# Two neighbouring pairs in one GpSimd product, and another order of loads, in the scan of a four-layer image kernel

## The chip, the cores and the metric

The kernel runs on one core of a Trainium2 chip. The metric is the time of one execution on the device, in microseconds. Before the change it is 32391.9 us, the median of 3 runs (32361.2 to 32406.12).

## The reference, cut to what matters

Eight images of 192 channels and 64 x 64 points pass through four layers. Layers 0 and 2 each hold a selective scan over the 4096 points in four directions k (by rows, by columns, and both backwards), with 16 states per channel. It is this recurrence that the change touches:

```
x_dbl = einsum('kdc,bkcl->bkdl', x_proj_w, xs)          # xs: x by rows, by columns, and both reversed
dts, Bs, Cs = x_dbl[:, :, :R], x_dbl[:, :, R:R + N], x_dbl[:, :, R + N:]
dt = softplus(einsum('kcr,bkrl->bkcl', dt_proj_w, dts) + dt_proj_b)
h = h * exp(dt_t * A) + (dt_t * x_t) * B_t               # for each of 4096 points, 192 channels, N = 16 states
y_t = sum over n of h[n] * C_t[n]                        # then the four directions are added up
```

The rest (layer norms, 1x1 and 3x3 convolutions, gates, a window layer) is the same in both kernels.

## The kernel before, in words

`scan_layer` runs 16 times, twice for each image. It cuts a direction of 4096 points into 4 chunks of TS = 1024, so it has NSTEP = 16 steps, each with one direction k and one chunk. The 192 channels stand as two halves h of 96 (HC). A step has NP = 12 pairs, pairs 0 to 5 for h = 0 and 6 to 11 for h = 1. A tile of 128 partitions holds 32 channels times 4 states, and a pair is two such tiles (8 states): pair r of a half takes the channels PAIR_Q[r] of (0, 1, 2, 2, 0, 1) and the states PAIR_N[r] of (0, 0, 0, 1, 1, 1). So pairs 0, 1, 2 share one set of states and pairs 3, 4, 5 the other. P counts pairs over the whole scan.

A pair goes through these operations:
- u = (dt\*x) \* B, 128x2048: on VectorE (L704) for pairs 0, 1, 4, 5 of a half, where ScalarE first copies dt\*x to PSUM (`copy_dx`, L634), and on GpSimd (`make_u`, L750) for pairs 2 and 3.
- the decays exp(dt\*A) on ScalarE, two of 128x1024 to PSUM (`decays`, L649), and the two scans on VectorE (`make_h`, L721). A decay waits until the scan two before it has ended.
- ScalarE keeps the last point of the states (`keep_last`, L658), which raises the semaphore `carried`.
- GpSimd multiplies the states by C in place (`times_c`, L758), which raises `hc_made`.
- TensorE sums over the states (`sum_states`, L563) into the two banks of y. When the sixth pair is summed, ScalarE adds the chunk to ys (`store_y`, L664), and TensorE first copies ys into the banks for the next half (L557).

The states live in a ring of RING = 6 slots, one per pair, and slot P % 6 is taken again when the pair before it there has been summed. What a step needs is made during the steps before it: TensorE projects (`project`, L547) a half chunk of the next step at pair 1 and one of the step after it at pair 7. ScalarE copies these (`copy_z`, L607) and does the softplus (L619) at pair 6. GpSimd multiplies dt by x (`times_x`, L738), once for each half. SyncE replicates dt (`load_dt`, L458) and dt\*x (`load_dx`, L471) over the states, sends B and C to HBM (`store_rows`, L449) and loads them back replicated (`load_b` and `load_c`, both L478).

All orders are written out by hand. Each engine goes through its list in the order of the code and waits in place. For ScalarE that is, in each pair P:

```
                    decays(2 * P + 2)
                    if r == 1 and P >= 6:
                        store_y(P // 6 - 1)
                    if r in (5, 2, 3, 4):
                        copy_dx(P + 2)
                    keep_last(P)
                    decays(2 * P + 3)
```

so `store_y` stands in the second pair of the next half. TensorE at pair P sums pair P - 2, and at p == 7 and p == 1 the projection stands ahead of that sum, which is then the sum of the sixth pair. SyncE's list also waits in place, for each load until what it overwrites has been read.

Of the kernel before, what the change touches and what calls it, by code (L numbers as in the profile page):

```python
# [15 lines left out]
ALU = mybir.AluOpType  # L16
# [13 lines left out]
TS = 1024  # L30
# [32 lines left out]
def semaphores(nc, stack, names):  # L63

    names = names.split()
    return namedtuple("Semaphores", names)(*[stack.enter_context(nc.semaphore(n)) for n in names])
# [271 lines left out]
def scan_layer(nc, t, rank, w_bc, w_bias, w_rank, w_alog, cols):  # L338
# [9 lines left out]
    NSTEP, NP = K * NCS, 12  # L348
    LAST = NSTEP * NP
    RING, DT_SLOTS = 6, 4  # L350
    cv = Carver(t.arena)
    ring = cv.take(128, RING * 2 * TS).rearrange("p (r u t) -> p r u t", r=RING, u=2)
    b_rep = cv.take(128, 4 * TS).rearrange("p (g t) -> p g t", g=4)
    c_rep = cv.take(128, 4 * TS).rearrange("p (g t) -> p g t", g=4)
# [50 lines left out]
    def vector_pairs(P):  # L405
        s, p, h, r = pair_of_step(P)
        return 8 * s + 4 * h + VEC_BEFORE[r]
# [6 lines left out]
    def last_pair(g):  # L414
        return 6 * (g // 3) + LAST_OF[g % 3]
# [7 lines left out]
    with ExitStack() as stack:  # L423
        S = semaphores(nc, stack, "weights a_exp a_ready wz_made wz_ready z_made z_copied rows_stored dt_made dx_made "
                       "d_copied u_vector u_pool decay h_made carried hc_made summed y_out")
# [5 lines left out]
        with nc.Block() as block:  # L431
            @block.sync
            def _(sp):
                sp.dma_start(ranks, w_rank.rearrange("p (w k c) -> p w k c", w=2, k=K)).then_inc(S.weights, 16)
                for k in range(K):
                    sp.dma_start(wz[:, k, :, HC:128], w_bc[:, 64 * k:64 * k + 64].rearrange("p (h m) -> p h m", h=2))\
                      .then_inc(S.weights, 16)
                sp.dma_start(bias, w_bias.rearrange("p (k o) -> p k o", k=K)).then_inc(S.weights, 16)
                sp.dma_start(neg_a, w_alog).then_inc(S.weights, 16)

                def store_rows(s):
                    if s >= NSTEP:
                        return
                    sp.wait_ge(S.z_copied, 4 * s + 4)
                    if s >= 2:
                        for n in range(2):
                            sp.wait_ge(b_loaded[n], 32 * (s - 1))
                            sp.wait_ge(c_loaded[n], 32 * (s - 1))
                    sp.dma_start(t.rows_scratch[s % 2], zbuf[HC:128, 0, :]).then_inc(S.rows_stored, 16)  # L449

                def load_dt(g):
                    if g >= 6 * NSTEP:
                        return
                    s, h, q = g // 6, g // 3 % 2, g % 3
                    sp.wait_ge(S.dt_made, s + 1)
                    if g >= DT_SLOTS:
                        sp.wait_ge(S.decay, 2 * last_pair(freed[g - DT_SLOTS]) + 2)
                    sp.dma_start(dt_rep[:, dt_slot[g], :], dt[32 * q:32 * q + 32, h, :].unsqueeze(1).broadcast_to([32, 4, TS]))\  # L458
                      .then_inc(dt_loaded[dt_slot[g]], 16)

                def load_dx(g):
                    if g >= 6 * NSTEP:
                        return
                    s, h, q = g // 6, g // 3 % 2, g % 3
                    sp.wait_ge(S.dx_made, 2 * s + h + 1)
                    if g >= 3:
                        if ON_VECTOR[LAST_OF[q]]:
                            sp.wait_ge(S.d_copied, vector_pairs(last_pair(g - 3)) + 1)
                        else:
                            sp.wait_ge(S.u_pool, pool_pairs(last_pair(g - 3)) + 1)  # L470
                    sp.dma_start(dx_rep[:, q, :], dx[32 * q:32 * q + 32, h, :].unsqueeze(1).broadcast_to([32, 4, TS]))\  # L471
                      .then_inc(dx_loaded[q], 16)

                def load_rows(s, rep, first, n, loaded):
                    sp.wait_ge(S.rows_stored, 16 * (s + 1))
                    for g in range(2 * n, 2 * n + 2):
                        rows = t.rows_scratch[s % 2, first + 4 * g:first + 4 * g + 4, :]
                        sp.dma_start(rep[:, g, :], rows.partition_broadcast(32)).then_inc(loaded, 16)  # L478

                def load_b(s, n):  # L480
                    if s >= NSTEP:
                        return
                    if s:
                        last = NP * (s - 1) + (8, 11)[n] + 1
                        sp.wait_ge(S.u_vector, vector_pairs(last))
                        sp.wait_ge(S.u_pool, pool_pairs(last))
                    load_rows(s, b_rep, 0, n, b_loaded[n])

                def load_c(s, n):
                    if s >= NSTEP:  # L490
                        return
                    if s:
                        sp.wait_ge(S.hc_made, NP * (s - 1) + (8, 11)[n] + 1)
                    load_rows(s, c_rep, NS, n, c_loaded[n])

                store_rows(0)
                load_dt(0)
                load_b(0, 0)
                load_dx(0)
                load_dx(1)  # L500
                load_dt(1)
                load_dx(2)
                load_dt(2)
                load_c(0, 0)
                load_b(0, 1)
                load_dt(3)
                for s in range(NSTEP):
                    load_c(s, 1)
                    load_dx(6 * s + 5)
                    load_dt(6 * s + 4)  # L510
                    load_dx(6 * s + 3)
                    store_rows(s + 1)
                    load_dt(6 * s + 5)
                    load_dx(6 * s + 4)
                    load_dt(6 * s + 6)
                    load_b(s + 1, 0)
                    load_dx(6 * s + 8)
                    load_dt(6 * s + 7)
                    load_dx(6 * s + 6)
                    load_c(s + 1, 0)  # L520
                    load_dt(6 * s + 8)
                    load_dx(6 * s + 7)
                    load_b(s + 1, 1)
                    load_dt(6 * s + 9)

# [205 lines left out]
            @block.gpsimd  # L731
            def _(pool):
                def times_x(s, h):
                    pool.wait_ge(S.dt_made, s + 1)
                    if s:
                        for q in range(3):
                            pool.wait_ge(dx_loaded[q], 16 * (2 * (s - 1) + h + 1))
                    pool.tensor_tensor(as_rows(dx[:, h, :]), as_rows(dt[:, h, :]), px(xs[:, h, :], s), ALU.mult)\  # L738
                        .then_inc(S.dx_made, 1)

                def make_u(P):
                    if P >= LAST:
                        return
                    s, p, h, r = pair_of_step(P)
                    n = PAIR_N[r]
                    pool.wait_ge(dx_loaded[PAIR_Q[r]], 16 * (P // 6 + 1))
                    pool.wait_ge(b_loaded[n], 32 * (s + 1))
                    if P >= RING:
                        pool.wait_ge(S.summed, P - RING + 1)
                    pool.tensor_tensor(ring[:, P % RING], dx_rep[:, PAIR_Q[r], :].unsqueeze(1).broadcast_to([128, 2, TS]),  # L750
                                       b_rep[:, 2 * n:2 * n + 2, :], ALU.mult).then_inc(S.u_pool, 1)

                def times_c(P):
                    s, p, h, r = pair_of_step(P)
                    n = PAIR_N[r]
                    pool.wait_ge(c_loaded[n], 32 * (s + 1))
                    pool.wait_ge(S.carried, P + 1)
                    pool.tensor_tensor(ring[:, P % RING], ring[:, P % RING], c_rep[:, 2 * n:2 * n + 2, :], ALU.mult)\  # L758
                        .then_inc(S.hc_made, 1)

                for h in range(2):
                    times_x(0, h)
                make_u(2)
                for P in range(LAST):
                    s, p, h, r = pair_of_step(P)
                    if P:
                        times_c(P - 1)
                    if r in (0, 5):
                        make_u(P + 3)
                    if p in (7, 8) and s + 1 < NSTEP:  # L770
                        times_x(s + 1, p - 7)
                times_c(LAST - 1)
        for s in (*dt_loaded, *dx_loaded, *b_loaded, *c_loaded):
            nc.gpsimd.sem_clear(s)
        end_phase(nc, S)
# [842 lines left out]
```

## Time and profile before

| | |
|---|---|
| median of 3 runs | 32391.9 us |
| profiled execution | 32355.67 us |
| its span | 32353.9 us |
| VectorE (DVE) busy | 24363.5 us, 75% |
| TensorE (PE) busy | 22059.0 us, 68% |
| GpSimd (POOL) busy | 20770.9 us, 64% |
| ScalarE (ACT) busy | 14451.6 us, 45% |
| mean granted clock of TensorE | 0.802 |

The busy shares are means over stages that differ: the scans fill two thirds of the span, and in other layers GpSimd does little. In the rows further down, a line of a timeline gives the start in the span, the duration, the engine, the line of the program, the operation, what it writes and reads, the shape, and in brackets how long the engine was idle before it and what released it. Successive equal instructions are merged (x3), and "SPq" is the queue of SyncE that issues DMAs. A matmul in fp32 stands there as two.

### The profile page before, as it was taken

The numbers are of one execution on the slowest core, as the hardware profiler recorded it, in microseconds if no ns is written. First come the engines' busy times: TensorE is split into PE (matmuls) and PEld (weight loads), VectorE is DVE, ScalarE is ACT, GpSimd is POOL, SyncE is SP. The second block draws the span as 40 slices with busy tenths as digits, with TensorE's granted clock in tenths as the row PEclk, the third lists the DMA queues.
The fourth block names the chain that finished last, engine by engine and source line by source line (L and its number), as shares of the span: only waits on it lengthen the run. The fifth ranks groups of instructions, "written<-read, shape, count | busy, mean of one in ns | idle before, by whom it ended". The sixth has DMA issues, their size and how long they took to land. (4 is left out here: it accounts for less than half of the span.)

```text
span 32353.9 us, 157017 instructions
## 1 busy us (share of the span) xinstructions
PE 22059.0 (68%) x40992; PEld 5780.3 (18%) x40992; DVE 24363.5 (75%) x12744; ACT 14451.6 (45%) x17385; POOL 20770.9 (64%) x5013
## 2 busy tenths in 40 slices
PE   7777477774777747777477774777747777477774
PEld 1121111211112111121111211112111121111211
DVE  8858688586885868858688586785868858688586
ACT  5545255452554525545255452454525545255452
POOL 6839368393683936839368393683936839368393
PEclk8878688786887868878688786887868878688786
DMA  4515345153451534515345153451534515345153
GB/s 111 117 44 132 74 111 117 44 131 73 111 117 45 131 74 110 117 44 131 73 112 117 44 132 73 111 118 44 132 73 111 117 45 131 75 109 117 44 131 73
DMA packets 1063990, 3083.35 MB, mean 95 GB/s; under 512 B 326904, under 2 KB 345496, under 8 KB 1053872
## 3 DMA queue, kind: packets, MB, share of 16 engines
q1 hardware_dynamic: 1063088, 3073.31, 42.3%
q8 instruction: 324, 5.31, 0.1%
q14 instruction: 578, 4.73, 0.0%
HBM read 1280.32 MB, written 165.22 MB: 45 GB/s over the span
## 5 line engine op out<-in xcount | busy, mean ns | idle before, releaser
L721 DVE TENSOR_TENSOR_SCAN arena<-ps,arena 128x1024 f32<-128x1024 f32 x6144 | 13945.3, 2317 | 980.6 <-ACT ps L649 980.5
L758 POOL TENSOR_TENSOR arena<-arena 128x2048 f32<-128x2048 f32 x3072 | 13851.5, 4524 | 1083.6 <-ACT arena L658 1066.5
L563 PE MATMUL ps<-arena,scan_consts 128*32 128x512 f32 x24576 | 12011.4, 660 | 3326.0 <-POOL arena L758 3324.5
L649 ACT ACTIVATE ps<-arena 128x1024 f32<-128x1024 f32 x6144 | 6814.0, 1110 | 6780.2 <-DVE arena L721 6775.3
L704 DVE TENSOR_TENSOR arena<-ps,arena 128x2048 f32<-128x2048 f32 x2048 | 4691.7, 2291 | 1968.3 <-ACT ps L634 1964.4
L563 PEld LDWEIGHTS ps<-arena,scan_consts 128*32 128x32 f32 x24576 | 2652.8, 120 | 12993.2 <-issue 8113.9
L750 POOL TENSOR_TENSOR arena<-arena 128x2048 f32<-128x2048 f32 x1024 | 4634.7, 4526 | 313.7 <-DMA arena<-arena 257.9
L547 PE MATMUL ps<-xs,arena 96*128 96x512 f32 (+1 forms) x4096 | 2983.4, 883 | 924.9 <-DVE arena L704 892.6
L738 POOL TENSOR_TENSOR arena<-arena,xs 96x1024 f32<-96x1024 f32 x512 | 1338.4, 2615 | 2192.0 <-ACT arena L619 2192.0
L1026 POOL TENSOR_TENSOR arena<-arena 96x1024 f32<-96x1024 f32 x192 | 446.1, 2343 | 3447.3 <-DVE arena L1132 3447.3
L634 ACT ACTIVATE ps<-arena 128x1024 f32<-128x1024 f32 x2048 | 2075.8, 1014 | 1179.9 <-DMA arena<-arena 1179.4
L124 PE MATMUL ps<-arena 96*96 96x512 f32 x3584 | 1813.3, 672 | 590.2 <-DVE arena L1149 284.0
L557 PE MATMUL ps<-ys,scan_consts 96*96 96x512 f32 x2048 | 1453.5, 838 | 783.0 <-ACT ys L664 783.0
L547 PEld LDWEIGHTS ps<-xs,arena 96*128 96x128 f32 (+1 forms) x4096 | 864.7, 222 | 2867.3 <-issue 1516.5
L664 ACT ACTIVATE ys<-ps 96x1024 f32<-96x1024 f32 x512 | 748.3, 1461 | 1321.7 <-PE ps L563 1321.5
L161 DVE RECIPROCAL arena<-arena 96x512 f32<-96x512 f32 x320 | 1070.0, 3344 | 238.8 <-ACT arena L177 238.8
L1372 DVE SCALAR_TENSOR_TENSOR arena<-arena 128x2554 f32<-128x2554 f32 (+2 forms) x192 | 1131.5, 5893 | 6.0
L1327 PE MATMUL ps<-arena 128*128 128x512 f32 (+1 forms) x320 | 203.3, 805 | 1271.0 <-DMA arena<-fold_scratch 1271.0
L1458 PE MATMUL ps<-ys,arena 128*96 128x512 f32 x512 | 255.3, 623 | 1065.6 <-DMA xs<-xs 1065.6
L124 PEld LDWEIGHTS ps<-arena 96*96 96x96 f32 x3584 | 655.6, 186 | 1750.0 <-issue 1075.6
L658 ACT ACTIVATE arena<-arena 128x2 f32<-128x2 f32 x3072 | 611.9, 199 | 511.4 <-DVE arena L721 387.5
L1309 POOL COPY arena<-arena 64x256 f32<-64x256 f32 (+2 forms) x40 | 45.3, 1154 | 1193.2 <-POOLq L80 1193.2
(121 smaller groups left out, 14352.4 us busy)
## 6 DMA issues: line engine op xcount, KB each, us to landing
arena<-arena SPq DMA_DIRECT2D x3072, 512.0 KB, 7.3
arena<-rows_scratch SPq DMA_DIRECT2D x2048, 512.0 KB, 7.2
rows_scratch<-arena SPq DMA_DIRECT2D x256, 128.0 KB, 8.0
gate_scratch<-arena SPq DMA_DIRECT2D x64, 384.0 KB, 3.4
arena<-gate_scratch SPq DMA_DIRECT2D x64, 384.0 KB, 5.6
xs<-x_in SPq DMA_DIRECT2D x8, 3072.0 KB, 23.8
out<-arena SPq DMA_DIRECT2D x64, 384.0 KB, 3.0
fold_scratch<-arena SPq DMA_DIRECT2D x8, 2916.0 KB, 16.6
```

The costliest lines, as they stand in the source:

```text
L124: m = pe.matmul(ps[0:HC, bank, :], w[:, h, j * HC:(j + 1) * HC], x[:, h, :], start=first and h == 0, stop=last and h == 1)
L547: mm = pe.matmul(ps[0:m, DBANK + o, :].rearrange("p (y x) -> p y x", x=W), wz[:, k, h, at:at + m], px(xs[:, h, :], s, half), start=h == 0, ...
L557: pe.matmul(ps[0:HC, YBANK + half, :].rearrange("p (y x) -> p y x", x=W), ident, px(ys[:, h, :], s, half), start=True, stop=False, skip_gr ...
L563: mm = pe.matmul(ps[32 * q:32 * q + 32, YBANK + half, :], state_sum, ring[:, P % RING, u, half * T:(half + 1) * T], start=False, stop=r == ...
L634: act.activation(d_banks, dx_rep[:, q, :], ACT.Copy).then_inc(S.d_copied, 1)
L649: act.activation(decay_bank(U), dt_rep[:, dt_slot[g], :], ACT.Exp, scale=neg_a[:, col:col + 1])\
L704: v.tensor_tensor(ring[:, P % RING], d_banks.unsqueeze(1).broadcast_to([128, 2, TS]), b_rep[:, 2 * n:2 * n + 2, :], ALU.mult).then_inc(S.u ...
L721: v.tensor_tensor_scan(state, flip(decay_bank(U), k), state, 0.0 if first else carry[:, p, u:u + 1], ALU.mult, ALU.add).then_inc(S.h_made, 1)
L738: pool.tensor_tensor(as_rows(dx[:, h, :]), as_rows(dt[:, h, :]), px(xs[:, h, :], s), ALU.mult)\
L750: pool.tensor_tensor(ring[:, P % RING], dx_rep[:, PAIR_Q[r], :].unsqueeze(1).broadcast_to([128, 2, TS]), b_rep[:, 2 * n:2 * n + 2, :], ALU ...
L758: pool.tensor_tensor(ring[:, P % RING], ring[:, P % RING], c_rep[:, 2 * n:2 * n + 2, :], ALU.mult)\
L1372: v.scalar_tensor_tensor(dst, src, tap, dst, ALU.mult, ALU.add).then_inc(S.taps, 1)
```

## The change

Three things change, all in `scan_layer`.

First, `times_c` takes a number of pairs. Pairs 0 and 1 of a half, and pairs 3 and 4, are multiplied by C in one instruction of 128x4096, which waits until both are carried and raises `hc_made` by two when it ends. Pairs 2 and 5 stay alone. Second, `times_x` stands at pairs 6 and 7 rather than 7 and 8, and in front of `make_u`. Third, SyncE's list has another order.

```
-                    load_dt(6 * s + 4)
-                    load_dx(6 * s + 3)
-                    store_rows(s + 1)
+                    store_rows(s + 1)
+                    load_dx(6 * s + 3)
+                    load_dt(6 * s + 4)
...
                     load_dt(6 * s + 7)
-                    load_dx(6 * s + 6)
+                    load_dx(6 * s + 7)
                     load_c(s + 1, 0)
                     load_dt(6 * s + 8)
-                    load_dx(6 * s + 7)
...
-                    pool.wait_ge(S.carried, P + 1)
-                    pool.tensor_tensor(ring[:, P % RING], ring[:, P % RING], c_rep[:, 2 * n:2 * n + 2, :], ALU.mult)\
-                        .then_inc(S.hc_made, 1)
+                    pool.wait_ge(S.carried, P + pairs)
+                    states = ring[:, r:r + pairs]
+                    c_rows = c_rep[:, 2 * n:2 * n + 2, :].unsqueeze(1).broadcast_to([128, pairs, 2, TS])
+                    pool.tensor_tensor(states, states, c_rows, ALU.mult).then_inc(S.hc_made, pairs)
...
-                    if P:
-                        times_c(P - 1)
+                    if r % 3 == 2:
+                        times_c(P - 2, 2)
+                    elif r % 3 == 0 and P:
+                        times_c(P - 1, 1)
+                    if p in (6, 7) and s + 1 < NSTEP:
+                        times_x(s + 1, p - 6)
                     if r in (0, 5):
                         make_u(P + 3)
-                    if p in (7, 8) and s + 1 < NSTEP:
-                        times_x(s + 1, p - 7)
```

On GpSimd, from pair 3 of a first half to pair 10 of the same step, this stood in a row before (L758 the product with C, L750 a u, L738 dt\*x):

```order
L758 TENSOR_TENSOR arena<-arena 128x2048 [waits carried,c_loaded1] x2
L750 TENSOR_TENSOR arena<-arena 128x2048 [waits summed,b_loaded0,dx_loaded2]
L758 TENSOR_TENSOR arena<-arena 128x2048 [waits carried,c_loaded1]
L750 TENSOR_TENSOR arena<-arena 128x2048 [waits summed,b_loaded1,dx_loaded2]
L758 TENSOR_TENSOR arena<-arena 128x2048 [waits carried,c_loaded0]
L738 TENSOR_TENSOR arena<-arena,xs 96x1024 [waits dx_loaded1,dx_loaded2,dx_loaded0,dt_made]
L758 TENSOR_TENSOR arena<-arena 128x2048 [waits carried,c_loaded0]
L738 TENSOR_TENSOR arena<-arena,xs 96x1024 [waits dx_loaded1,dx_loaded2,dx_loaded0,dt_made]
L758 TENSOR_TENSOR arena<-arena 128x2048 [waits carried,c_loaded0]
L758 TENSOR_TENSOR arena<-arena 128x2048 [waits carried,c_loaded1] x2
```

and this stands there now (the product is L761 in the changed kernel):

```order
L761 TENSOR_TENSOR arena<-arena 128x4096 [waits carried,c_loaded1]
L750 TENSOR_TENSOR arena<-arena 128x2048 [waits summed,b_loaded0,dx_loaded2]
L761 TENSOR_TENSOR arena<-arena 128x2048 [waits carried,c_loaded1]
L738 TENSOR_TENSOR arena<-arena,xs 96x1024 [waits dx_loaded1,dx_loaded2,dx_loaded0,dt_made]
L750 TENSOR_TENSOR arena<-arena 128x2048 [waits summed,b_loaded1,dx_loaded2]
L738 TENSOR_TENSOR arena<-arena,xs 96x1024 [waits dx_loaded1,dx_loaded2,dx_loaded0,dt_made]
L761 TENSOR_TENSOR arena<-arena 128x4096 [waits carried,c_loaded0]
L761 TENSOR_TENSOR arena<-arena 128x2048 [waits carried,c_loaded0]
L761 TENSOR_TENSOR arena<-arena 128x4096 [waits carried,c_loaded1]
```

Each two products that had one set of states are one row, and both products of dt and x stand right behind the product of pair 5, one of them ahead of the u of pair 9.

On SyncE, in the second half of the first step, from the load of dt\*x for pair 14 on, the queue was this (L471 loads dt\*x, L458 dt, L478 B or C):

```order
L471 DMA arena<-arena 128x1x1024 [waits u_pool,dx_made]
L458 DMA arena<-arena 128x1x1024 [waits decay,dt_made]
L471 DMA arena<-arena 128x1x1024 [waits d_copied,dx_made]
L478 DMA arena<-rows_scratch 128x1x1024 [waits rows_stored,hc_made]
L478 DMA arena<-rows_scratch 128x1x1024
L458 DMA arena<-arena 128x1x1024 [waits decay,dt_made]
L471 DMA arena<-arena 128x1x1024 [waits d_copied,dx_made]
```

and now it is this:

```order
L471 DMA arena<-arena 128x1x1024 [waits u_pool,dx_made]
L471 DMA arena<-arena 128x1x1024 [waits d_copied,dx_made]
L458 DMA arena<-arena 128x1x1024 [waits decay,dt_made]
L471 DMA arena<-arena 128x1x1024 [waits d_copied,dx_made]
L478 DMA arena<-rows_scratch 128x1x1024 [waits rows_stored,hc_made]
L478 DMA arena<-rows_scratch 128x1x1024
L458 DMA arena<-arena 128x1x1024 [waits decay,dt_made]
```

The last load of dt\*x of a step has moved ahead of the load of C, which waits for products.

TensorE's list is the same in both kernels. Around pair 7 it reads as follows (the sums of pairs 3 and 4, the projection, the sum of pair 5):

```order
L563 MATMUL ps<-arena,scan_consts 32x512 [waits hc_made]
L563 MATMUL ps<-arena,scan_consts 32x512 x3
L563 MATMUL ps<-arena,scan_consts 32x512 [waits hc_made]
L563 MATMUL ps<-arena,scan_consts 32x512 x3
L547 MATMUL ps<-xs,arena 128x512 [waits u_vector]
L547 MATMUL ps<-xs,arena 128x512
L547 MATMUL ps<-xs,arena 96x512 x2
L563 MATMUL ps<-arena,scan_consts 32x512 [waits hc_made]
L563 MATMUL ps<-arena,scan_consts 32x512 x3
```

Nothing moves here; the semaphore `hc_made`, for which four of these rows' groups wait, is now raised by two at once for pairs 3 and 4.

## Rows read from the trace of the kernel before

**Rows 1.** The page: engines, and a group by line (busy, mean ns, idle before).
```profile
PE 22059.0 (68%) x40992; PEld 5780.3 (18%) x40992; DVE 24363.5 (75%) x12744; ACT 14451.6 (45%) x17385; POOL 20770.9 (64%) x5013
...
L758 POOL TENSOR_TENSOR arena<-arena 128x2048 f32<-128x2048 f32 x3072 | 13851.5, 4524 | 1083.6 <-ACT arena L658 1066.5
```
**Rows 2.** Busy time in the first scan: PE, PEld, DVE, ACT, POOL, clock, DMA.
```profile
219.00:1530.00 1311.00, 1002.54 (x1896) 232.88 (x1896) 1151.76 (x512) 705.51 (x840) 1224.95 (x286) 0.88 0.56 128
```
**Rows 3.** The store of y in the first scan: ns min/median/max, first and last start.
```profile
L664 ACT ACTIVATE ys<-ps x32: 1019/1447/1932, 278.0 to 1526.0; 96x1024 f32<-96x1024 f32 x32
```
**Rows 4.** Timeline of GpSimd, 657 to 678 us.
```profile
657.62 4.52 POOL L758 TENSOR_TENSOR arena<-arena 128x2048 f32<-128x2048 f32 x1 [0.18 <-ACT arena L658]
664.36 4.52 POOL L758 TENSOR_TENSOR arena<-arena 128x2048 f32<-128x2048 f32 x1 [2.22 <-ACT arena L658]
668.83 4.52 POOL L750 TENSOR_TENSOR arena<-arena 128x2048 f32<-128x2048 f32 x1
673.31 4.53 POOL L758 TENSOR_TENSOR arena<-arena 128x2048 f32<-128x2048 f32 x1
```
**Rows 5.** Timeline of TensorE, 636 to 683 us.
```profile
636.18 5.40 PE L547 MATMUL ps<-xs,arena 96*128 96x512 f32 x8 [1.88 <-DVE arena L704]
...
668.93 6.53 PE L563 MATMUL ps<-arena,scan_consts 128*32 128x512 f32 x8 [3.12 <-POOL arena L758]
675.38 3.70 PE L547 MATMUL ps<-xs,arena 96*128 96x512 f32 x8
679.01 3.62 PE L563 MATMUL ps<-arena,scan_consts 128*32 128x512 f32 x8
```
**Rows 6.** Timeline of ScalarE, 645 to 683 us.
```profile
645.17 1.02 ACT L664 ACTIVATE ys<-ps 96x1024 f32<-96x1024 f32 x1 [1.09 <-PE ps L563]
...
664.01 0.20 ACT L658 ACTIVATE arena<-arena 128x2 f32<-128x2 f32 x1
...
682.67 1.02 ACT L664 ACTIVATE ys<-ps 96x1024 f32<-96x1024 f32 x1 [1.38 <-PE ps L563]
```
**Rows 7.** Timelines of three engines, where xs is read by columns.
```profile
322.12 1.87 ACT L664 ACTIVATE ys<-ps 96x1024 f32<-96x1024 f32 x1 [4.10 <-PE ps L563]
...
342.05 4.51 POOL L758 TENSOR_TENSOR arena<-arena 128x2048 f32<-128x2048 f32 x1 [2.23 <-ACT arena L658]
...
350.70 7.12 PE L547 MATMUL ps<-xs,arena 96*128 96x512 f32 x8 [0.47 <-DVE arena L704]
...
362.89 1.91 ACT L664 ACTIVATE ys<-ps 96x1024 f32<-96x1024 f32 x1 [3.91 <-PE ps L563]
...
371.76 2.87 POOL L738 TENSOR_TENSOR arena<-arena,xs 96x1024 f32<-96x1024 f32 x1
```
**Rows 8.** Timeline of TensorE; stretches with its granted clock (third number from the end).
```profile
379.16 12.56 PE L563 MATMUL ps<-arena,scan_consts 128*32 128x512 f32 x24 [3.68 <-POOL arena L758]
...
675.40:679.00 3.60, 3.60 (x9) 1.31 (x8) 3.32 (x2) 3.42 (x4) 3.60 (x2) 1.00 0.70 82
1207.40:1214.30 6.90, 6.90 (x8) 2.27 (x8) 6.90 (x4) 2.67 (x4) 6.90 (x2) 0.51 0.39 128
350.70:357.70 7.00, 7.00 (x8) 1.66 (x8) 6.72 (x4) 5.70 (x6) 7.00 (x3) 0.73 0.50 70
```
**Rows 9.** Groups of GpSimd by line and shape, in other layers.
```profile
L1026 POOL TENSOR_TENSOR arena<-arena 96x1024 f32<-96x1024 f32 x192 | 446.1, 2343 | 3447.3 <-DVE arena L1132 3447.3
...
L1318 POOL TENSOR_TENSOR arena<-arena 128x5832 f32<-128x5832 f32 x8 | 137.3, 17168 | 472.1 <-ACT arena L1348 472.1
```
**Rows 10.** Timelines of SyncE's queue and of ScalarE, 652 to 713 us.
```profile
652.99 3.71 SPq L449 DMA_DIRECT2D rows_scratch<-arena  x1
...
700.36 1.17 SPq L478 DMA_DIRECT2D arena<-rows_scratch  x2
...
702.27 0.55 SPq L471 DMA_DIRECT2D arena<-arena  x1
...
711.85 1.03 ACT L634 ACTIVATE ps<-arena 128x1024 f32<-128x1024 f32 x1 [3.87 <-DMA arena<-arena]
```

More of the change, by code:

```diff
@@ L509, in _ @@
                     load_dx(6 * s + 5)
+                    store_rows(s + 1)
+                    load_dx(6 * s + 3)
                     load_dt(6 * s + 4)
-                    load_dx(6 * s + 3)
-                    store_rows(s + 1)
+                    load_dx(6 * s + 4)
                     load_dt(6 * s + 5)
-                    load_dx(6 * s + 4)
+                    load_b(s + 1, 0)
                     load_dt(6 * s + 6)
-                    load_b(s + 1, 0)
                     load_dx(6 * s + 8)
+                    load_dx(6 * s + 6)
                     load_dt(6 * s + 7)
-                    load_dx(6 * s + 6)
+                    load_dx(6 * s + 7)
                     load_c(s + 1, 0)
                     load_dt(6 * s + 8)
-                    load_dx(6 * s + 7)
                     load_b(s + 1, 1)
@@ L751, in make_u, with times_c @@
                                        b_rep[:, 2 * n:2 * n + 2, :], ALU.mult).then_inc(S.u_pool, 1)
-                def times_c(P):
+                def times_c(P, pairs):
                     s, p, h, r = pair_of_step(P)
@@ L765, in _ @@
                     s, p, h, r = pair_of_step(P)
-                    if P:
-                        times_c(P - 1)
+                    if r % 3 == 2:
[4 more added lines that the diff above has]
+                        times_x(s + 1, p - 6)
                     if r in (0, 5):
                         make_u(P + 3)
-                    if p in (7, 8) and s + 1 < NSTEP:
-                        times_x(s + 1, p - 7)
-                times_c(LAST - 1)
+                times_c(LAST - 1, 1)
         for s in (*dt_loaded, *dx_loaded, *b_loaded, *c_loaded):
```

## The prediction

> **What bounds the kernel now.** I read four views, in this order. The page first [rows 1]: no engine is busy throughout (VectorE 24363.5 us of 32353.9, GpSimd 20770.9), and the products with C (L758), a line of the scan layer, are two thirds of GpSimd's time. The layer runs 16 times; one run of it is a stretch of 1311 us in which GpSimd is busy 1224.95, VectorE 1151.76, TensorE 1002.54 [rows 2]. So the change touches about 16 x 1300 = 20,800 us, in which two engines are nearly full and neither quite.
>
> What sets the pace must come from a step. I number its pairs 0 to 11 and call pairs 0 to 5 and 6 to 11 its halves. Sums on TensorE end a half, and a store of y on ScalarE (L664) follows each: the first of a scan starts at 278.0, the 32nd at 1526.0 [rows 3], so 31 intervals take 1248.0 us, 40.3 each. The timelines from the store at 645.17 to the one at 682.67 show the circle (37.5 us; xs is read by rows of the image here) [rows 4 to 6]:
> - ScalarE works in program order, so a decay of the third pair stands behind the store. Once VectorE has that decay it runs on almost without a gap, and pair 4 is carried (L658) at 664.01.
> - GpSimd has been idle 2.22 us for it, multiplies pair 4 by C from 664.36, makes a u, and multiplies pair 5 from 673.31 to 677.84.
> - TensorE sums pair 4 (668.93, 6.53 us), projects for a later step (L547, 675.38, 3.70 us), and only then sums pair 5, at 679.01. The store follows at 682.67.
>
> So the half is ended by a queue of three things on TensorE, with GpSimd's last product 1.2 us ahead of it. Where xs is read by columns the same half takes from 322.12 to 362.89, 40.8 us: the projection takes 7.12 us, the store 1.87 instead of 1.02, and pair 4 is multiplied 19.9 us after the store (342.05) and not 19.2 [rows 7].
>
> **The change, part by part.**
>
> *The product over two pairs.* GpSimd now waits until both pairs are carried, and tells TensorE of both at the end. For pairs 0 and 1 that costs nothing: carried 1.1 us after the store, multiplied by 10.0, summed by 19; queued behind are product 2 (to 14.5) and sum 2 (to about 22.6), and the u of pair 6 on VectorE, which needs the slot of pair 0 at 19 to 20, has it by 16. For pairs 3 and 4 it does cost. Before, pair 3 was multiplied from 657.62 and so summed before 664, while VectorE was still on pair 4 [rows 4]. Now both start where pair 4 did, 19.2 us after the store. Duration: 96x1024 takes 2343 ns and 128x2048 takes 4524 [rows 1, 9], a fixed 162 ns and 2.13 ns per element, so 4096 take 8.9 us. The nearest rows on the other side are 5832 elements in 17168 ns [rows 9], 2.94 ns each, 12.1 us; two separate ones back to back 2 x 4.48 = 8.96 (668.83 to 673.31) [rows 4]. I take 8.9. GpSimd saves at most 0.16 us x 4 a step, 0.64 x 256 = 164 us of its own time, and that is worth nothing, since GpSimd waits for pair 4 anyway.
>
> At 28.1 us after the store TensorE gets two sums at once, has been idle for some 5.5 us by then, and its queue holds: sum 3, sum 4, projection, sum 5. This is the term that decides. A sum takes 3.62 us at the full clock [rows 5], but 6.53 after an idle of 3.12 us [rows 5]; 24 matmuls, three sums, after 3.68 us idle take 12.56 [rows 8], so two take 12.56 - 3.62 = 8.9. Two sums: between 7.24 (no slow stretch) and 6.53 + 3.62 = 10.2; I take 9.0. Then the projection: by rows of the image it took 3.70 directly behind a sum, at granted 1.00, and 5.40 after a gap of 1.88 [rows 5, 8]; now it stands behind 9 us of work, so 3.7. By columns it takes 7.12 at granted 0.73 [rows 7, 8], and at 0.51 its 8 matmuls fill the 6.90 us of their stretch as well [rows 8], so 7.1 at any clock. Then sum 5 with 3.62, since its product is done by 28.1 + 2 x 4.48 = 37.1, long before.
>
> One half by rows: 19.2 + 8.9 + 9.0 + 3.7 + 3.6 + 0.1 (hand-overs, 0.05 each) = 44.5 us. By columns: 19.9 + 8.9 + 9.0 + 7.1 + 3.6 + 0.1 = 48.6. Half of the k directions are of each kind: mean 46.6, against 40.3 now.
>
> The Trainium skill, TensorE: Matmul & The Clock Gate, section Part 2, says that TensorE may pull weight loads ahead while matmuls stay in program order. Sum 5 starting only behind the projection, 1.2 us after its product, agrees [rows 4, 5]. If a matmul could pass, sum 5 would not pay for the projection and the half would be the one of the first rival below.
>
> *dt\*x a pair earlier.* Two products of 2.87 us (by columns) [rows 7] go ahead of the u of pair 9. In the second half GpSimd then has, behind product 5: x, u, x, then products 6 and 7 over two pairs, which end some 12.6 us after the store; product 8 ends at 17.1, and 9 with 10 wait for pair 10 until 19.2 as in the first half. The loads of dx for the next step can go earlier too. So nothing of it reaches the end: 0. It waits for the softplus, which stands in ScalarE's list right behind the last decay of pair 6, while product 5 now ends 37.1 us after the store. If that cover were gone it would be 2.9 us once a step.
>
> *The order of the loads.* The copy of dx for the second pair of a step (L634) waited 3.87 us for a DMA at 711.85 [rows 10], and VectorE behind it; its load was issued at 702.27, behind the load of C, which waits for product 8 [rows 10]. Now it goes ahead of that load, some 5 us earlier: the wait goes. But what is late next? The projection waits for the u that follows the copy, and in the new queue it cannot start before 28.1 + 9.0 = 37.1 us after the store, when even the late u would be there (about 33). So the 3.87 us per step, 256 x 3.87 = 990 us, are given to an engine that then waits for the store: 0. Against it, the store of the rows (3.71 us of issue) now stands ahead of the load of dx for pair 6. Before, that load went just before it, some 7 us after the store (652.99 - 645.17 = 7.8, less 0.7). Now the store of the rows can go once z is copied, about 3.3 after the store of y, and the load at about 7 as before. With the 9.6 us (702.27 to 711.85) of the late one it lands by 16.7; its copy stands right ahead of the carry at 664.01, so at 17.7 [rows 6, 10]: 0.
>
> **The sum.** In a scan 27 intervals are full ones and 4 near its end have no projection (44.5 - 3.7 and 48.6 - 7.1, mean 41.2): 27 x 46.6 + 4 x 41.2 = 1423 us, against 1248.0 [rows 3]: +175. The half before the first store gets the same queue, +5. 16 x 180 = 2880 us. The profiled execution took 32355.67 us, its span 32353.9; 32356 + 2880 = 35236. The median of the timed runs, 32391.9, is 0.1% above it, so 35270.
>
> **Rivals.**
> 1. *TensorE's queue is not in the way* (sum 5 starts as soon as its product is there). Then the half is 19.2 + 8.9 + 4.5 + 4.5 + 3.6 + 0.1 = 40.8 by rows and 41.5 by columns, mean 41.2: +0.9 x 31 x 16 = 450, 32,840 us. For it: product 5 is GpSimd's and only 9 us behind the double product. Against it: sums 3 and 4 alone take 7.24 at least, and the projection 3.7 more.
> 2. *Faster: the stall on dx was a real one and goes.* In the second half of a step the u came 3.87 us late and the projection and the store with it. If the double product never has to wait, that is, if GpSimd is two pairs behind VectorE when it comes to pairs 3 and 4, the halves keep their length and 3.5 us a step come back: 32,390 - 16 x 15 x 3.5 = 31,550 us. It decides if the double product starts by 40.3 - 25.3 = 15.0 us after the store. Against it: GpSimd already stands idle for pair 4 at 19.2, in both kinds of half [rows 4, 7].
> 3. *The double product is slow*, 12.1 us: +3.2 x 31 x 16 = 1590 on top, 36,860 us. Nothing but the 81-element rows of L1318 speaks for it.
> 4. *No net change*: a small loss in the first half meets the 3.5 us of the second. 32,390.
>
> **How the numbers follow.** Forecast 0.78, rival 1 0.06, rival 2 0.06, rival 3 0.08, rival 4 0.02. The forecast's own bounds: two sums at 7.24 and no more gives 44.8 as the mean of a half and 34,380 us; two sums at 10.2 with a projection at 5.4 by rows gives 48.7, 36,300 us. I set the range from 34,300 to 36,400, which leaves out rivals 1, 2 and 4 and most of rival 3, 2 in 10. Under 0.2% (65 us) a measurement of this kernel can't be told from no change. Faster 0.06, within 0.2% 0.02, slower 0.92.
>
> **What would show it.** The store's first and last start in the first scan: about 1420 us apart, not 1248. In a half: the double product starts 19 us after the store (GpSimd idle before it, released by L658) and takes 8.9 us; on TensorE a gap of 5 us, then 16 matmuls of sums in about 9 us, the projection straight behind, then 8 matmuls and the store. VectorE's idle time ahead of L721, released by ScalarE, grows from some 2 us a half to about 9, and that ahead of L704 for the DMA of dx is gone. I am wrong if the double product starts earlier than 17 us after the store, if the projection runs before sums 3 and 4, or if the product takes over 10 us.

## The result and the profile after

The changed kernel takes 34592.77 us (median of 4 runs, 34572.99 to 34598.3) against 32376.55 us before (4 runs, 32311.17 to 32406.12): 1.0686 times as long, 95% interval 1.0668 to 1.0705. The profiled execution took 34598.3 us with a span of 34596.5, so 2242.6 us more than the span before. I had forecast 35,270 us, with a range from 34,300 to 36,400: slower, by the mechanism that the runs below show, but with 2880 us of loss where 2243 were measured.

The page of the changed kernel (engine totals; then groups by line with busy time, mean ns, idle time before them and its releaser) answers to [rows 1]:

```profile
PE 20529.7 (59%) x40992; PEld 5406.7 (16%) x40992; DVE 24365.9 (70%) x12744; ACT 14440.5 (42%) x17385; POOL 20617.0 (60%) x3989
...
L721 DVE TENSOR_TENSOR_SCAN arena<-ps,arena 128x1024 f32<-128x1024 f32 x6144 | 13960.4, 2318 | 4015.3 <-ACT ps L649 4015.3
...
L704 DVE TENSOR_TENSOR arena<-ps,arena 128x2048 f32<-128x2048 f32 x2048 | 4692.0, 2291 | 1059.9 <-ACT ps L634 967.5
...
L634 ACT ACTIVATE ps<-arena 128x1024 f32<-128x1024 f32 x2048 | 2068.9, 1010 | 155.6 <-DMA arena<-arena 155.6
```

VectorE's work is what it was (24363.5 us before), GpSimd has 154 us less of it, and TensorE's matmuls are busy for less time as well. What grew is waiting: VectorE's idle time ahead of the scans (L721) is 4015.3 us, where it was 980.6. The wait for the DMA of dt\*x (L634) has fallen from 1179.9 us to 155.6, and nothing came of it.

The groups of GpSimd by shape, and the store of y in the first scan, which answers to [rows 3]:

```profile
L761 POOL TENSOR_TENSOR arena<-arena 128x4096 f32<-128x4096 f32 x1024 | 9058.8, 8846 | 3434.0 <-ACT arena L658 3259.5 <-PE ps L563 174.3
L761 POOL TENSOR_TENSOR arena<-arena 128x2048 f32<-128x2048 f32 x1024 | 4634.1, 4525 | 0.0
...
L664 ACT ACTIVATE ys<-ps x32: 1019/1446/1907, 281.8 to 1658.9; 96x1024 f32<-96x1024 f32 x32
```

The double product takes 8.85 us (8.9 forecast), and all that the products with C wait stands in front of it (3434.0 us; the single ones wait 0.0). The 31 intervals of the first scan take 1377.1 us instead of 1248.0. Over all 16 scans they take 1387.5 in the mean instead of 1251.2.

One half by rows of the image, from the store at 687.94 to the one at 730.08, in three timelines of the changed kernel (start, duration, engine, line; in brackets the idle time before it):

```profile
687.94 1.02 ACT L664 ACTIVATE ys<-ps 96x1024 f32<-96x1024 f32 x1 [7.52 <-PE ps L563]
...
706.78 0.20 ACT L658 ACTIVATE arena<-arena 128x2 f32<-128x2 f32 x1
...
730.08 1.02 ACT L664 ACTIVATE ys<-ps 96x1024 f32<-96x1024 f32 x1 [6.01 <-PE ps L563]
...
689.22 13.31 POOL L761 TENSOR_TENSOR arena<-arena 128x4096 f32<-128x4096 f32 x2 [3.10 <-ACT arena L658]
707.15 8.84 POOL L761 TENSOR_TENSOR arena<-arena 128x4096 f32<-128x4096 f32 x1 [4.62 <-PE ps L563]
...
720.43 4.53 POOL L761 TENSOR_TENSOR arena<-arena 128x2048 f32<-128x2048 f32 x1
...
698.11 8.97 PE L563 MATMUL ps<-arena,scan_consts 128*32 128x512 f32 x24 [7.14 <-POOL arena L761]
716.05 6.81 PE L563 MATMUL ps<-arena,scan_consts 128*32 128x512 f32 x16 [8.97 <-POOL arena L761]
722.79 3.70 PE L547 MATMUL ps<-xs,arena 96*128 96x512 f32 x8
726.42 3.62 PE L563 MATMUL ps<-arena,scan_consts 128*32 128x512 f32 x8
```

This is the order of the prediction: the double product starts 19.2 us after the store and takes 8.84, then come two sums in a row (6.81 us, where 9.0 were put), the projection straight behind, the sum of pair 5, the store. The product of pair 5 was there at 724.96, 1.5 us ahead of its sum. The bracket of 707.15 names TensorE, whose sums of pairs 0 to 2 ended just before, at 707.08. But this product waits for no semaphore of TensorE; pair 4 was carried at 706.98, and for that it waited, as the bracket by columns below says.

The same half by columns (from 329.69 to 377.54, 47.85 us) answers to [rows 7]:

```profile
329.69 1.87 ACT L664 ACTIVATE ys<-ps 96x1024 f32<-96x1024 f32 x1 [11.56 <-PE ps L563]
...
349.64 8.84 POOL L761 TENSOR_TENSOR arena<-arena 128x4096 f32<-128x4096 f32 x1 [4.54 <-ACT arena L658]
...
358.53 8.04 PE L563 MATMUL ps<-arena,scan_consts 128*32 128x512 f32 x16 [9.35 <-POOL arena L761]
366.50 7.12 PE L547 MATMUL ps<-xs,arena 96*128 96x512 f32 x8
373.55 3.95 PE L563 MATMUL ps<-arena,scan_consts 128*32 128x512 f32 x8
```

### The profile page after: what moved, and what is told of

Same layout as the page of the kernel before. It is cut to its first block and busy times, and to the rows that moved or that the text cites. A ratio compares the mean times of both kernels' runs of the same rounds, so it can differ in the third digit from the quotient of the medians.

```text
span 34596.5 us, 154969 instructions
## 1 busy us (share of the span) xinstructions
PE 20529.7 (59%) x40992; PEld 5406.7 (16%) x40992; DVE 24365.9 (70%) x12744; ACT 14440.5 (42%) x17385; POOL 20617.0 (60%) x3989
## 5 line engine op out<-in xcount | busy, mean ns | idle before, releaser
L721 DVE TENSOR_TENSOR_SCAN arena<-ps,arena 128x1024 f32<-128x1024 f32 x6144 | 13960.4, 2318 | 4015.3 <-ACT ps L649 4015.3
L761 POOL TENSOR_TENSOR arena<-arena 128x4096 f32<-128x4096 f32 (+1 forms) x2048 | 13669.7, 6686 | 3434.0 <-ACT arena L658 3259.5
L563 PE MATMUL ps<-arena,scan_consts 128*32 128x512 f32 x24576 | 10690.3, 728 | 7694.5 <-POOL arena L761 7694.5
L704 DVE TENSOR_TENSOR arena<-ps,arena 128x2048 f32<-128x2048 f32 x2048 | 4692.0, 2291 | 1059.9 <-ACT ps L634 967.5
L563 PEld LDWEIGHTS ps<-arena,scan_consts 128*32 128x32 f32 x24576 | 2384.9, 131 | 16309.3 <-POOL arena L761 8741.9
L750 POOL TENSOR_TENSOR arena<-arena 128x2048 f32<-128x2048 f32 x1024 | 4626.1, 4518 | 316.7 <-DMA arena<-arena 256.2
L547 PE MATMUL ps<-xs,arena 96*128 96x512 f32 (+1 forms) x4096 | 2811.1, 836 | 321.0 <-DVE arena L704 288.7
L738 POOL TENSOR_TENSOR arena<-arena,xs 96x1024 f32<-96x1024 f32 x512 | 1331.7, 2602 | 2194.9 <-ACT arena L619 2194.9
L634 ACT ACTIVATE ps<-arena 128x1024 f32<-128x1024 f32 x2048 | 2068.9, 1010 | 155.6 <-DMA arena<-arena 155.6
L547 PEld LDWEIGHTS ps<-xs,arena 96*128 96x128 f32 (+1 forms) x4096 | 767.2, 198 | 2164.5 <-issue 1774.4
L989 PE MATMUL ps<-arena 49*96 49x512 f32 x1024 | 799.6, 949 | 0.0
```

The lines of the kernel that those rows point to most:

```text
L547: mm = pe.matmul(ps[0:m, DBANK + o, :].rearrange("p (y x) -> p y x", x=W), wz[:, k, h, at:at + m], px(xs[:, h, :], s, half), start=h == 0, ...
L563: mm = pe.matmul(ps[32 * q:32 * q + 32, YBANK + half, :], state_sum, ring[:, P % RING, u, half * T:(half + 1) * T], start=False, stop=r == ...
L634: act.activation(d_banks, dx_rep[:, q, :], ACT.Copy).then_inc(S.d_copied, 1)
L704: v.tensor_tensor(ring[:, P % RING], d_banks.unsqueeze(1).broadcast_to([128, 2, TS]), b_rep[:, 2 * n:2 * n + 2, :], ALU.mult).then_inc(S.u ...
L721: v.tensor_tensor_scan(state, flip(decay_bank(U), k), state, 0.0 if first else carry[:, p, u:u + 1], ALU.mult, ALU.add).then_inc(S.h_made, 1)
L761: pool.tensor_tensor(states, states, c_rows, ALU.mult).then_inc(S.hc_made, pairs)
```

## The experiments

The queue theory says: the loss is made by the double product over pairs 3 and 4, which starts when pair 4 is carried and gives TensorE two sums late and at once, ahead of the projection and the last sum. Its rivals lay the loss on the loads, on dt\*x, or on the other double product. Four kernels take the change apart. All ratios are against the kernel before on the same chip. Its median was 32376.55 us beside the changed kernel, 32347.85 beside runs 1 to 4 and 32325.79 beside runs 5 to 8, so a difference in us between these groups can be off by up to 50.

**1. Only pairs 3 and 4 one by one again.** In the changed kernel:

```
-                    if r % 3 == 2:
+                    if r == 2:
                         times_c(P - 2, 2)
-                    elif r % 3 == 0 and P:
+                    elif r != 1 and P:
                         times_c(P - 1, 1)
```

> The changed kernel, but pairs 3 and 4 of a half are multiplied by C one by one again; pairs 0 and 1 stay in one product, and the loads and dt*x stay in their new places. Queue theory (the loss is made by the double product over pairs 3 and 4, which gives TensorE two sums at once, 28 us after the store of y, ahead of the projection and the last sum): the loss goes as a whole and the stall on dx stays gone, so the second halves, 42 us in the kernel before, come down to GpSimd's own 38.7 us a half: about 31,900 us, between 31,500 and 32,150. Rival (the loss comes from the new order of loads or of dt*x): it stays near 34,600 us. Second rival (the double product over pairs 0 and 1 costs as well, since it waits for pair 1, which is carried only after the store): 32,500 to 33,500 us.

Measured: 31880.38 us, ratio 0.9857 (0.9842 to 0.9872). The whole loss goes, and the kernel is 1.4% under the one before.

**2. Only the new loads**, in the kernel before: the new list of SyncE, with products and dt\*x as they were.

> The kernel before with the new order of loads alone. Queue theory: the stall on dx (1180 us of ScalarE, about 3.5 us a step) goes, and here nothing of TensorE's queue hides that; a step by rows then meets GpSimd's 77.3 us of work, one by columns about 81.5, so about 31,900 us, between 31,600 and 32,200. Rival (the loads make the loss): above 32,500 us. If the stall was hidden before as well: 32,380 us.

Measured: 31838.74 us, ratio 0.9844 (0.9828 to 0.9861). The page of this kernel:

```profile
L721 DVE TENSOR_TENSOR_SCAN arena<-ps,arena 128x1024 f32<-128x1024 f32 x6144 | 13947.6, 2317 | 1430.3 <-ACT ps L649 1430.3
...
L758 POOL TENSOR_TENSOR arena<-arena 128x2048 f32<-128x2048 f32 x3072 | 13848.8, 4528 | 560.2 <-ACT arena L658 560.0
...
L634 ACT ACTIVATE ps<-arena 128x1024 f32<-128x1024 f32 x2048 | 2070.9, 1011 | 209.0 <-DMA arena<-arena 208.8
```

The wait for the DMA of dt\*x falls by 971 us and the kernel gets 509 us faster. The other half does not reach the end: VectorE waits 450 us more ahead of the scans, while GpSimd's waits for the carry halve, from 1066.5 to 560.0.

**3. Only the double products**, in the kernel before.

> The kernel before with the double products alone; loads and dt*x in their old places. Queue theory: the whole loss is here, and the stall on dx is hidden behind TensorE's queue, so 34,600 us, within 150 of the changed kernel, although ScalarE still waits about 1000 us for the DMA of dx. Rival (loads or dt*x make the loss): near 32,400 us. If the new loads did give something back in the changed kernel: 34,900 us or more.

Measured: 34584.17 us, ratio 1.0691 (1.0675 to 1.0707). It is the time of the changed kernel. And yet, in its page,

```profile
L721 DVE TENSOR_TENSOR_SCAN arena<-ps,arena 128x1024 f32<-128x1024 f32 x6144 | 13956.7, 2317 | 3014.9 <-ACT ps L649 3014.9
...
L704 DVE TENSOR_TENSOR arena<-ps,arena 128x2048 f32<-128x2048 f32 x2048 | 4691.2, 2291 | 2072.3 <-ACT ps L634 2033.6
...
L634 ACT ACTIVATE ps<-arena 128x1024 f32<-128x1024 f32 x2048 | 2073.4, 1012 | 1219.3 <-DMA arena<-arena 1219.3
```

ScalarE waits 1219 us for dt\*x here and 156 in the changed kernel, at the same time. VectorE's idle time shows where the rest went: ahead of L721 and L704 together it is 5087 us here and 5075 in the changed kernel (2949 before), only more of it stands ahead of L704 here. So with the double products that wait is hidden as a whole, and without them (run 2) half of it was real.

**4. Only dt\*x a pair earlier**, in the kernel before.

> The kernel before with dt*x a pair earlier and ahead of the u of pair 9, nothing else. Queue theory: dt*x has its place in GpSimd's list and adds nothing; product 6 comes 2.5 us later than before and is not waited for: 32,380 us, within 150. Rival (it delays the u of pair 9 and, through it, VectorE): +2.9 us a step, 33,100 us.

Measured: 32350.49 us, ratio 1.0001 (0.9992 to 1.0011). It is worth nothing. Run 1 (with it and the double product of pairs 0 and 1) and run 2 (without both) differ by 42 us, 0.1%.

The next three ask how the double product costs what it costs.

**5. The burst alone.** Run 1's kernel, but the product of pair 3 raises nothing and that of pair 4 raises `hc_made` by two. TensorE gets two sums at once, but earlier than in the changed kernel.

> Pairs 3 and 4 are multiplied one by one, as in the version with only pairs 0 and 1 doubled (31,880 us), but TensorE is told of both only when the product of pair 4 ends. So it gets the burst of two sums, though 23.7 us after the store and not 28.1, and GpSimd's own time stays what it was. Queue theory: the two sums take 6.8 to 7.9 us as in the changed kernel, end at 31, and the projection ends at 35 by rows (the product of pair 5 is there at 32.7, so hardly a loss) and at 39 by columns (2 to 2.5 us lost a half): 32,350 to 32,800 us, so the burst alone is about a quarter of the loss, and the later start and the 8.9 us of one double product are the rest. Rival (the burst itself makes all of it): near 34,600. Rival (it is only GpSimd's late start): 31,900.

Measured: 32646.38 us, ratio 1.01 (1.0085 to 1.0115). It is 766 us slower than run 1; from run 1 to the changed kernel it is 2712. So the burst alone makes 28% of the loss. The rest is that the double product ends later. I had put 4.4 us for that; over the halves of the two traces the sums of pairs 3 and 4 start 24.6 us after the store here and 28.4 in the changed kernel, 3.8 us apart, and 3.8 x 512 = 1950 us, where 1946 were measured. By rows the timelines of TensorE and GpSimd in this kernel show why the burst costs little there:

```profile
714.08 7.01 PE L563 MATMUL ps<-arena,scan_consts 128*32 128x512 f32 x16 [4.79 <-POOL arena L761]
721.02 3.70 PE L547 MATMUL ps<-xs,arena 96*128 96x512 f32 x8
724.65 3.62 PE L563 MATMUL ps<-arena,scan_consts 128*32 128x512 f32 x8
...
691.77 22.26 POOL L761 TENSOR_TENSOR arena<-arena 128x4096 f32<-128x4096 f32 x4
```

The stores are 38.9 us apart (689.37 and 728.31), about the 38.7 that I estimate for GpSimd's own work in a half (77.3 a step: 16 instructions at 4.48 us and two products of dt and x). GpSimd goes through its products from 691.77 to 714.03 without a gap; it, too, is full here.

**6. Two sums into the same columns.** I had put 9.0 us for two sums; over the 512 halves of the changed kernel they take 6.7 to 8.3, 7.4 in the mean. In its timeline the 16 matmuls take 6.81 us. At full clock one starts every 0.43 us, so 16 in a row would need 6.9 us, and here the first four even ran at half the clock (granted 0.53 from 716.10 to 719.20). To see whether they run beside each other, the sum of pair 4 was sent to the 32 partitions of pair 3. This kernel leaves pair 4's share out of the channels that it belongs to, so its y is wrong; only its time is read.

```
-                    q = PAIR_Q[r]
+                    q = 2 if r == 4 else PAIR_Q[r]
```

> The changed kernel, but the sum of pair 4 is written to the same 32 partitions of y as that of pair 3, so y is summed wrongly for a third of the channels; nothing else differs. 
Measured: 35173.5 us, ratio 1.0882 (1.0866 to 1.0899), 581 us more than the changed kernel (631 with each taken against the kernel before on its own chip). The timeline:

```profile
684.26 9.03 PE L563 MATMUL ps<-arena,scan_consts 128*32 128x512 f32 x16 [8.07 <-POOL arena L761]
693.22 3.70 PE L547 MATMUL ps<-xs,arena 96*128 96x512 f32 x8
```

Over the 512 halves the two sums take 8.9 us in the mean now. The stretches show it directly. In the changed kernel, at full clock, 1.70 us in the middle of the pair of sums hold 9 matmuls and 1.70 us at their end 6; in this one they hold 5 (behind the length of the stretch: TensorE busy, and its matmuls, cut ones included):

```profile
719.20:720.90 1.70, 1.70 (x9) 0.53 (x8) 1.42 (x2) 1.69 (x4) 1.70 (x2) 1.00 0.00 0
721.00:722.70 1.70, 1.70 (x6) 0.31 (x3) 1.70 (x1) 0.60 (x1) 1.70 (x1) 1.00 0.49 89
```
```profile
733.80:735.50 1.70, 1.70 (x5) 0.44 (x4) 1.70 (x2) 0.38 (x1) 1.70 (x1) 1.00 0.52 135
```

So the first four matmuls of the second sum run beside the last four of the first, and only there (in 496 of the 512 halves; in 16 it is six): 1.5 us a half. The rival, the clock alone, falls. The cost was smaller than I expected (581 us against 860): the two sums take 1.5 us more and not 1.7, and the last sum takes 0.3 us less here (3.9 in the mean against 4.2), which leaves 1.2 us a half, 600 in all. The two sums share both the columns of the array and the place in PSUM in this run, so it doesn't say which of the two keeps them apart.

**7. The projection ahead of the sums of pairs 3 and 4**, in the changed kernel. TensorE's list, at pair 5 and pair 11 instead of 7 and 1:

```
-                    if p == 7:
-                        pe.wait_ge(S.u_vector, vector_pairs(P + 1))
+                    if p == 5:
+                        pe.wait_ge(S.u_vector, vector_pairs(P + 3))
                         project(s + 2, 0)
```

> The changed kernel, but in TensorE's list the projection stands ahead of the sum of pair 3 and no longer behind that of pair 4. The u it waits for is made 27.7 us after the store, just before the double product ends at 28.1, so it starts at 27.8 after an idle stretch, at the low clock (5.4 to 7.1 us by rows, 7.1 by columns), and the three sums follow it in a row, partly beside each other. Queue theory (the order projection, sum, sum, sum only fills time in which TensorE was idle and takes no work away): by rows 28 + 6 + 6 + 3.6 = 43 to 43.6 as now, by columns 28.7 + 7.1 + 6 + 3.6 = 45.4 against 47.8: about 34,000 us, between 33,700 and 34,300. Rival (TensorE's queue isn't the limit): no change, 34,590 us.

Measured: 33462.75 us, ratio 1.0353 (1.0335 to 1.037), 1130 us faster than the changed kernel and below the range that I expected. A half by rows (L707 makes the u here, three lines further down than L704):

```profile
693.46 6.50 PE L547 MATMUL ps<-xs,arena 96*128 96x512 f32 x8 [9.16 <-DVE arena L707]
699.89 7.11 PE L563 MATMUL ps<-arena,scan_consts 128*32 128x512 f32 x24
```

The projection takes 6.50 us in place of 3.70, since TensorE was idle before it, but 24 matmuls behind it take 7.11 at granted 1.00: three sums, of which the second and third both start beside the one before. I had put 9.6 for them. TensorE's queue is the limit, and what stands in it together matters as much as its order.

**8. A faster one.** The new loads alone (run 2), GpSimd multiplies pair 5 before it makes the u of pair 8, and TensorE sums pair 5 before it projects:

```
                 for P in range(LAST + 2):
+                    if P >= 2:
+                        sum_states(P - 2)
...
-                    if P >= 2:
-                        sum_states(P - 2)
...
-                    if r in (0, 5):
+                    if r == 0:
+                        if P:
+                            make_u(P + 2)
                         make_u(P + 3)
```

> A try for a faster kernel: the one with only the new loads (31,840 us), and GpSimd multiplies pair 5 before it makes the u of pair 8, and TensorE sums pair 5 before it projects. Queue theory: the projection leaves the chain to the store; the product of pair 5 ends 30 us after the store, the store can come at 35 us, VectorE's and GpSimd's own 36 and 38.7 us a half then bound it, and by columns ScalarE waits some us for the projection: 31,300 us, between 31,000 and 31,800. Rival (the late projection holds ScalarE's copy of z, with the decays behind it, for longer than it frees): 32,000 to 32,900 us.

Measured: 31556.36 us, ratio 0.9763 (0.9749 to 0.9778): the fastest here, 2.4% under the kernel before. Its page, and a half by rows in the timelines of TensorE and ScalarE:

```profile
L721 DVE TENSOR_TENSOR_SCAN arena<-ps,arena 128x1024 f32<-128x1024 f32 x6144 | 13912.0, 2317 | 83.9 <-ACT ps L649 75.2 <-POOL arena L750 7.0 <-issue 0.4
...
L704 DVE TENSOR_TENSOR arena<-ps,arena 128x2048 f32<-128x2048 f32 x2048 | 4693.8, 2292 | 2046.3 <-ACT ps L634 2039.7 <-PE ps L563 0.8
...
L607 ACT ACTIVATE arena<-ps,arena 128x512 f32<-128x512 f32 (+1 forms) x1024 | 680.9, 680 | 947.3 <-PE ps L547 941.5
...
L664 ACT ACTIVATE ys<-ps 96x1024 f32<-96x1024 f32 x512 | 751.3, 1467 | 209.1 <-PE ps L563 207.5
...
696.49 3.62 PE L563 MATMUL ps<-arena,scan_consts 128*32 128x512 f32 x8 [0.85 <-POOL arena L758]
700.04 3.70 PE L547 MATMUL ps<-xs,arena 96*128 96x512 f32 x8
...
700.76 1.00 ACT L664 ACTIVATE ys<-ps 96x1024 f32<-96x1024 f32 x1
```

The store in this half waits for nothing; over the whole run it waits 209 us, against 1792 in run 2. VectorE's idle time ahead of the scans is down from 1430 us in run 2 to 84. But ahead of L704, behind ScalarE's copy, it is up from 999 to 2046: ScalarE now waits 947 us ahead of its copies of the projection (L607; 205 in run 2) and 658 for the DMA of dt\*x (L634; 209 in run 2). So part of what was freed is spent there, as its rival said. The two together fall by 300 us, and the kernel is 282 us faster than run 2. The move on GpSimd and the one on TensorE were not run apart, so what each brings stays open.

## Why the prediction was right, and what was mis-sized

- *Where the double product starts and how long it takes.* 19.2 us after the store by rows and 19.95 by columns, as put; 8.85 us against 8.9. Rival 3 (12.1 us) is out.
- *Pairs 0 and 1 doubled cost next to nothing.* Run 1 has this double product and run 2 does not; they differ by 42 us, 0.1%.
- *TensorE's queue.* Sum, sum, projection, sum in that order, with the projection at 3.70 us by rows and 7.12 by columns, both as put. Rival 1 would have given 32,840 us; the product of pair 5 waits 1.5 us for its turn even by rows. Run 7 shows the same from the other side.
- *The term that failed: the two sums at 9.0 us.* They take 7.4 in the mean. What I left out is the overlap: run 6, with the overlap gone, takes 8.9. I had read my figure off three sums in 12.56 us after a gap [rows 8]; there the first sum ran mostly at granted 0.50, and only the other two at full clock. And the lower end that I gave, 2 x 3.62 = 7.24, was no bound, since the shortest pair took 6.7: a sum behind another doesn't cost 3.62. 1.6 us x 31 x 16 = 790 us, more than the 638 us by which 35,236 missed the profiled 34,598. A second term was off the other way: the last sum was put at 3.6 and takes 4.2 in the mean, 3.62 behind a projection of 3.7 us but 5.0 behind one of about 7 (3.95 in the half above). 0.6 x 31 x 16 = 300 us. The other 150 or so lie in terms of some 0.1 us each, as the hand-overs, and were not taken apart.
- *TensorE's gap ahead of the two sums.* I had put 5.5 us and it is 9.0 by rows (9.35 by columns), since the sums of pairs 0 to 2 end 19.1 us after the store and not at 22.6. TensorE is idle then, so this costs nothing by itself.
- The Trainium skill, TensorE: Matmul & The Clock Gate, section Part 3, says that small matmuls at different tile positions run concurrently in the array, and that the column tile follows from the output's first partition in PSUM. Pairs 3 and 4 write to partitions 64 to 95 and 0 to 31; run 6 gave them one place and the overlap of 1.5 us was gone. The trace agrees, for half of each sum. I had weighed only the rule on program order, which holds as well: the projection waited for both.
- *dt\*x earlier: 0.* Run 4: ratio 1.0001.
- *The loads: the stall goes, worth 0 here.* L634's wait went from 1179.9 to 155.6 us, and run 3 shows that what VectorE no longer waits ahead of L704 it waits ahead of L721, behind the store. Rival 2 held for the loads alone: in the kernel before they bring 1.6%, not the 2.6% that the 3.5 us a step would be. A step of run 2 takes 78.6 us, near the 77.3 that I estimate for GpSimd's own work; that this is what bounds it then is not shown.
- *VectorE's idle time ahead of L721*: 4015.3 / 512 = 7.8 us a half, about 9 put; that the shorter sums account for the difference is argued, not shown.

## What to carry to other kernels

Merging two instructions of one engine saves their fixed cost (154 us of GpSimd here) and takes away the hand-over between them: the consumer gets its work late and in one lump. The same merge was almost free for pairs 0 and 1 (run 1 against run 2) and made the whole loss for pairs 3 and 4. Before such a merge, look for what the consumer still has to do between that work and the end of the chain; here it was a projection and a last sum on TensorE. And take a change apart before judging it: one of its three parts was worth 1.6% by itself and was hidden by another.

## What was not expected of the hardware

Two sums of 8 matmuls with 32 output columns each, ready together and for different columns, take 6.7 to 8.3 us in a row where the same two for one place take 8.9 in the mean, and three take 7.11 us at full clock where one takes 3.62. The store of the rows, 128 KB, lands in 1.9 us in the changed kernel against 8.0 before (the median of its 256 issues); it stood behind two loads of 512 KB in the queue and now stands ahead of them. The order is not the whole of it, as with the same new order it takes 2.7 us in run 1, 3.7 in run 2 and 6.2 in run 8. The cause stays open.
